# A fourth weight buffer, and the layernorm's 1/sqrt on ScalarE, in a linear-attention and mixture-of-experts layer

**Trace summary.** How to read it: one execution, slowest core, us unless ns; L and a number is a source line. 1 busy time by engine, 2 the same in 40 slices (tenths; PEclk the granted TensorE clock), 3 DMA queues, 4 the chain that set the end, 5 groups by cost and what they waited for, 6 DMA issues and landing times.

```text
span 2954.8 us, 27908 instructions; the slowest of 8 cores (2941.1 to 2954.8 us)
## 1 busy us (share of the span) xinstructions
PE 1872.0 (63%) x10144; PEld 898.1 (30%) x10144; DVE 1123.0 (38%) x2224; ACT 441.7 (15%) x557; POOL 143.6 (5%) x265
## 2 busy tenths in 40 slices
PE   1634545934796449944698348964499446984495
PEld 0222212422343224422244223432244222432242
DVE  0243322353334433354333543354333533334334
ACT  1321010311012110211003110121103110031100
POOL 1000000000000000000000000000000000000000
PEclk8756777956898669966799568975699667995697
DMA  5530466410333013420234112430134202341031
GB/s 178 201 129 15 163 227 224 147 50 15 135 116 146 24 57 143 143 79 8 86 143 143 50 43 107 142 130 15 57 143 143 79 8 109 119 150 45 35 121 51
DMA packets 63357, 304.02 MB, mean 103 GB/s; under 512 B 8172, under 2 KB 8428, under 8 KB 43766
## 3 DMA queue, kind: packets, MB, share of 16 engines
q1 hardware_dynamic: 34326, 163.80, 15.8%
q0 software_dynamic: 28896, 138.43, 12.4%
HBM read 260.26 MB, written 41.94 MB: 102 GB/s over the span
## 4 chain that ended last, share of the span: by engine, by line
PE 51%; DVE 19%; DMA 13%; issue 9%; ACT 6%; DVEq 1%; POOL 0%; ACTq 0%; SPq 0%; POOLq 0%
PE q L908 25%; PE q L744 6%; PE q L381 5%; DMA wb<-escr 4%; DMA wb<-ewT 4%; PE q L436 3%; DMA xtl<-xT 3%; PE q L750 2%; PE q L442 2%; PE q L562 2%; DVE x1f L764 1%; DVE x1f L893 1%; DVE S_f L634 1%; ACT wb L263 1%; ACT x1t_bf L811 1%
## 5 line engine op out<-in xcount | busy, mean ns | idle before, releaser
L908 PE MATMUL q<-wb,x1t_bf 128*128 128x512 bf16 x4096 | 926.3, 389 | 108.9 <-DVE x1f L893 59.4
L908 PEld LDWEIGHTS q<-wb,x1t_bf 128*128 128x128 bf16 x4096 | 407.8, 100 | 626.7 <-issue 168.6
L922 DVE SCALAR_TENSOR_TENSOR x1f<-q,w_all,x1f 128x1024 f32<-128x1024 f32 x256 | 328.0, 1283 | 469.4 <-PE q L908 469.4
L381 PE MATMUL q<-xt_bf,wb 128*128 128x512 bf16 x1024 | 244.2, 396 | 127.9 <-DMA wb<-escr 43.0
L744 PE MATMUL q<-wb,attnTb 128*128 128x512 bf16 x512 | 175.6, 519 | 42.3 <-ACT attnTb L735 42.3
L381 PEld LDWEIGHTS q<-xt_bf,wb 128*128 128x128 bf16 x1024 | 101.7, 101 | 265.5 <-issue 159.4
L562 PE MATMUL q<-qt_bf,ktz 128*128 128x128 bf16 x512 | 55.3, 289 | 192.4 <-DVE qtz L540 175.8
L404 ACT ACTIVATE etmp<-q,bqc_s 128x512 f32<-128x512 f32 x64 | 44.8, 700 | 802.0 <-PE q L381 793.1
L678 PE MATMUL q<-vext_bf,msc_bf 128*128 128x65 bf16 x512 | 42.5, 206 | 174.8 <-DVE msc_bf L582 167.7
L764 DVE TENSOR_TENSOR x1f<-q,x0c 128x1024 f32<-128x1024 f32 x32 | 39.2, 1224 | 292.3 <-PE q L750 292.3
L197 POOL DMA_DIRECT2D wb<-escr x126 | 67.2, 533 | 1696.1 <-PE q L908 771.3
(11 more groups left out here) (86 smaller groups left out, 1623.3 us busy)
## 6 DMA issues: line engine op xcount, KB each, us to landing
wb<-escr SPq DMA_DIRECT2D x70, 1024.0 KB, 5.0
wb<-escr POOLq DMA_DIRECT2D x70, 1024.0 KB, 7.0
wb<-ewT SPq DMA_DIRECT2D x16, 2048.0 KB
escr<-wb SPq DMA_DIRECT2D x12, 2048.0 KB, 7.3
xtl<-xT POOLq DMA_DIRECT2D x64, 256.0 KB, 3.1
x0c<-x POOLq DMA_DIRECT2D x32, 512.0 KB, 4.4
out<-osb POOLq DMA_DIRECT2D x32, 512.0 KB, 2.9
wb<-escr SPq DMA_DIRECT2D x56, 256.0 KB, 3.0
```

Source lines behind the costliest of these rows:

```text
L381: fn = lambda e, src=src, k=k, f=f: e.matmul(quad[2 + (f % 4) // 2][:, ((f % 4) % 2) * 512:((f % 4) % 2 + 1) * 512], src[:, k * 1024 + f * ...
L908: fn = lambda e, src=src, k=k, c=c, qi=qi, hh=hh: e.matmul(quad[qi][:, hh * 512:(hh + 1) * 512], x1t_bf[:, c * 1024 + k * 128: c * 1024 + ...
L922: e.scalar_tensor_tensor(x1f[:, c * 1024:(c + 1) * 1024], quad[qi][:], w_all[:, c * 8 + e_i: c * 8 + e_i + 1], x1f[:, c * 1024:(c + 1) * 1 ...
```

**Old kernel.**

| what | value |
|---|---|
| time, median of 3 runs | 2967.38 us (2959.07 to 3106.13) |
| the profiled execution's own time | 2956.31 us |
| its span | 2954.8 us on the slowest core (2941.1 to 2954.8 on the eight) |
| mean granted TensorE clock | 0.780 on that core (0.780 to 0.785) |
| busy: TensorE / DVE / ScalarE | 1872.0 us (63%) / 1123.0 us (38%) / 441.7 us (15%) |
| chain that ended last: TensorE / DVE / DMA | 51% / 19% / 13% |
| DMA | 304.02 MB, mean 103 GB/s |

**Computes.**

```python
# x: (8, 4096, 1024); 16 heads of 64; chunks of 128; 8 experts, top 2
x = _layernorm(x + attn(x))          # linear attention, phi(t) = elu(t) + 1
x = _layernorm(x + ffn(x))
def _layernorm(x, axis=-1, eps=1e-5):
    m = jnp.mean(x, axis=axis, keepdims=True)
    v = jnp.var(x, axis=axis, keepdims=True)
    return (x - m) / jnp.sqrt(v + eps)
# attn, per chunk, with carried S (64x64) and z (64):
#   scores = tril(q k^T); num = scores v + q S; den = q . (cumsum(k) + z)
#   out = num / den; S += k^T v; z += sum k;  then out @ Wo.T
# ffn: gates = softmax(x gate_w^T); all 8 experts are 1024x1024 matmuls,
#   the two with the largest gates are summed, weighted by them
```

**Patch.** A fourth weight buffer `wb3`, with semaphores of its own, joins the rotation; it is also filled at the start, so three buffers serve in the first superchunk and four afterwards. In both layernorms `rsqrt_dve`, thirteen small dependent DVE instructions, is replaced by a Sqrt activation on ScalarE and a DVE reciprocal.

```diff
-    wb = [sb(f"wb{j}", [128, 8192], BF16) for j in range(3)]
+    wb = [sb(f"wb{j}", [128, 8192], BF16) for j in range(4)]
...
-    wbuf_free = [[], [], []]
-    slot_store = [[], [], []]
+    wbuf_free = [[], [], [], []]
+    slot_store = [[], [], [], []]
...
@@ tail_chunk
         vagg = B.op("DVE", lambda e, j=j: e.bn_aggr(mnv[j][:], lnst[j][:]),
                     inc="cdv")
-        vrs = rsqrt_dve(mnv[j][:, 1:2], rstd[j][:], rsq[j],
-                        [("cdv", vagg)])
+        B.wait("ACT", "cdv", vagg)
+        vsq = B.op("ACT", lambda e, j=j: e.activation(
+            sdev[j][:], mnv[j][:, 1:2], AF.Sqrt, bias=eps_c[:, 0:1]), inc="cac")
+        B.wait("DVE", "cac", vsq)
+        vrs = B.op("DVE", lambda e, j=j: e.reciprocal(rstd[j][:], sdev[j][:]),
+                   inc="cdv")
         B.wait("DVE", "cdv", vrs)
...
@@ ln2_out
-            vrs = rsqrt_dve(mnv2[:, 1:2], rstd2[:], rsq[2],
-                            [("cdv", vagg)])
+            B.wait("ACT", "cdv", vagg)
+            vsq = B.op("ACT", lambda e: e.activation(
+                sdev2[:], mnv2[:, 1:2], AF.Sqrt, bias=eps_c[:, 0:1]), inc="cac")
+            B.wait("DVE", "cac", vsq)
+            vrs = B.op("DVE", lambda e: e.reciprocal(rstd2[:], sdev2[:]),
+                       inc="cdv")
             B.wait("DVE", "cdv", vrs)
...
     if stage >= 1:
         feed_weight(0)
         feed_weight(1)
+        feed_weight(3)
```

More of the change, by code:

```diff
@@ L49, in __init__ @@
         for name in ("cpe", "cdv", "cac", "cpl", "dmc", "dwl0", "dwl1",
-                     "dwl2", "dwm0", "dwm1", "dwm2", "dscr", "dxt0", "dxt1",
-                     "dx00", "dx01", "dos0", "dos1", "dtap"):
+                     "dwl2", "dwl3", "dwm0", "dwm1", "dwm2", "dwm3", "dscr",
+                     "dxt0", "dxt1", "dx00", "dx01", "dos0", "dos1", "dtap"):
             h = es.enter_context(nc.semaphore(name))
@@ L1062, in build @@
         B.wait("POOL", cn, B.val(cn))
-    for cn in ("dmc", "dwl0", "dwl1", "dwl2", "dscr", "dtap"):
+    for cn in ("dmc", "dwl0", "dwl1", "dwl2", "dwl3", "dscr", "dtap"):
         B.wait("SP", cn, B.val(cn))
-    for cn in ("dwm0", "dwm1", "dwm2"):
+    for cn in ("dwm0", "dwm1", "dwm2", "dwm3"):
         B.wait("POOL", cn, B.val(cn))
```

**Forecast.** Outside the feed-forward stretch, the prediction took DVE's program order as the bound. Its terms, 68 + 8 + 6 + 9 + 16 - 10 = 97 us off 2967, gave about 2872 us, between 2830 and 2930.

**Outcome.** Run time went down by 3.3%.

The changed kernel takes 2865.61 us (median of 8 runs, 2861.67 to 2867.99) against 2966.01 us before, measured beside it: ratio 0.9669, 95% interval 0.9657 to 0.9682, about 98 us less.

A forecast was written before the change was run, and what follows sets the result against it.

The forecast's parts named there:

- The second layernorm gives 68 us: Second layernorm ahead of the masked scores' eviction: four Sqrts share one load, 9.7 us saved, seven times, 68 us.
- an estimated 0.9 us from aggregate to apply without a load: Layernorm block between aggregate and apply: Sqrt, two hand-overs and reciprocal take 0.9 us instead of 3.65 us.
- 8 us more at the end: Second layernorm at the end of the run: some 8 us more saved.
- The first layernorm pays two loads per block and gives 6 + 9 us: First layernorm, 32 blocks: 2.75 us saved less two loads each, 6 us; seven blocks finding Sqrt loaded, 9 us more.
- the loads stand on the path: First layernorm: loads for Sqrt and the gate's Exp, 1.28 us each, were charged against the 2.75 us saved per block.
- The fourth buffer gives 16 us at the reloads: TensorE's waits for reloaded weights, 43.0 us: the buffer removes all but the longest, saving 16 us.
- the long one stays: End of the first superchunk: the longest reload wait, 26.7 us, hangs on the landing buffer and remains.
- The first superchunk loses 10 us: First superchunk: one more matrix fed ahead holds up ScalarE and DVE before projection evictions, a loss of 10 us.
- attention 37 us later, 27 us given back: First superchunk: waiting for the extra landing delays attention 37 us; one landing less later, with its cast, returns some 27 us.

**Why the prediction was right.**

The main cause of the 98 us is that the second layernorm, which stands in DVE's queue where TensorE waits for what comes behind it, became shorter. It stands ahead of the eviction of the masked scores, for which TensorE waits. The change makes that stretch 9.85 us shorter in superchunk 3, and over seven superchunks the way from the V projection to the first output projection fell from 462.8 to 393.7 us, 69.1 of the 90.5 us between the two profiled executions. With Sqrt in the second layernorm alone the kernel took 0.9769 of the time of before; with the buffer alone 0.9988, no change that can be measured. That the place is what costs is shown by a kernel with the old thirteen steps, and DVE as busy as before (1124.5 us), in which only this layernorm was moved to where DVE waits for the next output projections: 2802.08 and 2808.47 us.

The prediction was 2872 us (its terms, 97 us off 2967, give 2870), measured were 2865.61 us. Its terms are measured below in the two profiled executions, which differ by 90.5 us: 69.1 + 10.1 + 9.4 + 17.6 - 15.7, against 68 + 8 + 15 + 16 - 10. The mechanism holds term by term; in these stretches the first layernorm and the first superchunk came out some 6 us worse each, so that a total closer than that is luck. Point by point:

- *The second layernorm gives 68 us, since four Sqrts share one table load.* Right: 69.1 us in that stretch. There were 8 loads for its 32 Sqrts, and an estimated 0.9 us from aggregate to apply without a load measured 0.83 us. The rule of the Trainium skill, "ScalarE: Activation LUTs", section "Table sets: the hidden batching unit", to group activations by table set, agrees with these counts.
- *8 us more at the end.* The stretch behind the last output projection fell by 10.1 us.
- *The first layernorm pays two loads per block and gives 6 + 9 us.* The three blocks between first and fourth output projection gave 9.4 us in seven superchunks, which is not clear of noise (with the buffer alone the same stretches moved by 6.6 us); the fourth block cannot be told apart. That the loads stand on the path, as was assumed, holds for the sum: brought forward into ScalarE's idle time, the 65 loads gave back 77.4 us of their 83, though more than their length in the attention stretches and less than half of it elsewhere. The two layernorms together, without the buffer, gave 95 us against 68 + 8 + 6 + 9 = 91. Split up, the two do not add as their names suggest: the second alone brings 69 us, because it also makes the gate's first Exp reload in seven superchunks (9 us), and the first then brings 26 us; less those 9 us that is 17, against 6 + 9.
- *The fourth buffer gives 16 us at the reloads.* The stretches from fourth output projection to the next V projection gave 17.6 us, with the buffer alone 17.9. The chain that ended last gives those transfers 132 us, but TensorE waited only 43.0 us for them and worked through the rest, and the right size was in its waits, with one long one of 26.7 us set aside. The prediction said that the long one stays. It did not, as a wait for a reload: after, those waits come to 2.3 us in all. Where the fourth buffer was first filled at the end of the first superchunk, it was there, 29.0 us. What the first superchunk costs is in the next point.
- *The first superchunk loses 10 us: attention 37 us later, 27 us given back.* The first output projection came at 221.20 us instead of 184.83, 36.4 us later, and the V projection of superchunk 1 15.7 us later, so 20.7 us came back instead of 27. In proportion this is the term that was furthest off. The delay itself was right; what was too high is the time given back, taken as one whole landing with its cast. Gain and loss of the buffer thus nearly cancel, 17.6 against 15.7 us, where the prediction had 16 against 10. With the buffer fed only from superchunk 1 on, that projection came 11.0 us sooner and the kernel took 2853.72 us.

The delay is seen in TensorE's part of the timeline of the kernel after, at the start (columns as above):

```profile
49.69 6.00 PE L381 MATMUL q<-xt_bf,wb 128*128 128x512 bf16 x16 [7.89 <-ACT wb L263]
112.50 8.77 PE L381 MATMUL q<-xt_bf,wb 128*128 128x512 bf16 x31 [56.81 <-ACT etmp L409]
...
173.36 5.61 PE L436 MATMUL q<-wb,xt_bf 128*128 128x512 bf16 x16 [10.89 <-ACT vext_bf L452]
...
202.85 2.14 PE L562 MATMUL q<-qt_bf,ktz 128*128 128x128 bf16 x16 [14.61 <-DVE ktm_bf L477]
```

TensorE stands 56.81 us for ScalarE's eviction, which stands behind the casts of the second and the third matrix in ScalarE's queue, and resumes the Q projection at 112.50 us; before, with the second matrix alone ahead, the chain has it resume at 82.12 us. ScalarE's own rows show the order, first in the kernel before:

```profile
64.68 3.62 ACT L263 ACTIVATE wb<-wb 128x4096 bf16<-128x4096 f32 x1 [14.38 <-DMA wb<-wkT]
68.20 0.67 ACT L404 ACTIVATE etmp<-q,bqc_s 128x512 f32<-128x512 f32 x1
```

and in the kernel after, where the cast of the third matrix waits 35.84 us for its landing:

```profile
104.12 3.62 ACT L263 ACTIVATE wb<-wb 128x4096 bf16<-128x4096 f32 x1 [35.84 <-DMA wb<-wvT]
107.64 0.67 ACT L404 ACTIVATE etmp<-q,bqc_s 128x512 f32<-128x512 f32 x1
```

Later waits for ScalarE and DVE (10.89 and 14.61 us) stand behind casts of experts in the same way.

**What to carry to other kernels.**

Before shortening small steps, ask what stands behind them in the same engine's queue: the same layernorm, with the same thirteen steps, cost 24 us in each superchunk ahead of the masked scores; moved into gaps of some 9.3 us in which DVE waits for TensorE, it made the stretches there 5.4 us longer in seven superchunks together. When a function moves to ScalarE, count the table loads on both sides, also those of the function that is used next, and bring the load forward with a tiny activation where ScalarE is idle. A deeper prefetch is worth the waits that its consumer shows, not the share of transfers in the chain, and it should not put new work of the evicting engines ahead of the evictions.

**What the runs showed of the hardware.**

A table load took 1.283 us in each of the 65 cases, whether Exp or Sqrt came in, and the activation followed 0.01 to 0.02 us after its end (1263.73 + 1.28 = 1265.01, Sqrt at 1265.02). Copy ran between Exp and Sqrt without a load of its own: the superchunks have eight loads each, and the last has nine, with the Sqrt of its own second layernorm. A small Sqrt with a bias in memory took 0.294 us, a hand-over from DVE to ScalarE 0.08 to 0.09 us and one back 0.11 us.

The Trainium skill, "ScalarE: Activation LUTs", section "What ACT_TABLE_LOAD costs", gives 1283 ns for the load, with which the trace agrees, and 1380 ns of drain on top for each switch. That drain did not show here. In the changed kernel ScalarE had mostly been idle ahead of the loads, but in the kernel with the tiny activations the loads stand directly behind an activation, as here, and began 0.01 to 0.03 us after its end:

```profile
1284.01 1.04 ACT L801 ACTIVATE x1c_bf<-x1f 128x1024 bf16<-128x1024 f32 x1
1285.07 1.28 ACT L803 ACT_TABLE_LOAD   x1
1286.36 0.29 ACT L803 ACTIVATE dmy<-eps_c 128x1 f32<-128x1 f32 x1
```

65 switches at the 2.66 us that this section gives would be an estimated 173 us, and bringing them forward gave back 77.4 us; the measurement decides.
